# Expert weights of a token tile captured early, and a last tile with its own way out

## The chip, the cores and the metric

One core of a Trainium2 chip runs the whole program. The metric is the device time of one execution in microseconds, and the lower the better. The core has five engines with queues of their own: TensorE (PE in the profile, its weight loads PEld), VectorE (DVE), ScalarE (ACT), GpSimd (POOL) and SyncE (SP). They meet only at semaphores. DMAs are issued from the queues of SP, ACT and POOL.

## The reference

64 sequences of 32 tokens (2048 tokens, width 512) go through three layers, each added to its own input after a layer norm: a causal cross-attention to a context, a self-attention, and a mixture of experts. The change is in the third:

```python
logits = jnp.einsum('gsd,de->gse', router_input, router_logits.astype(dtype))
probs = jax.nn.softmax(logits32, axis=-1)
_, choices = jax.lax.approx_max_k(logits32, k=k)          # k = 2 of 8 experts
...
weights = probs / renorm
...
gate_out = jax.lax.ragged_dot(sorted_xs, w_gate.astype(dtype), group_sizes=tokens_per_expert)
gate_out = gate_out.reshape(gate_out.shape[0], 2, H)
activation = jax.nn.gelu(gate_out[:, 0, :]) * gate_out[:, 1, :]
expert_outputs = jax.lax.ragged_dot(activation, linear.astype(dtype), group_sizes=tokens_per_expert)
...
out = expert_outputs[xs_reverse_argsort].reshape((G, S, k, -1))
out = jnp.einsum('blkd,blk->bld', out, combine_weights, preferred_element_type=out.dtype)
```

## The kernel before

The attentions run first, in a block of their own. `mixture_of_experts` then normalises the tokens, routes them, and writes rows of 512 inputs and 8 expert weights each to `xn_dram` in DRAM. From there on it works in **tiles**: 128 rows that share one expert. A table made on the chip says which rows belong to tile `s` and where each expert's tiles end. Every expert has at least two tiles; here there are 35 in all, and one more is gathered and not used.

Each engine has its own program over the tiles, written out by hand; `over_tiles` calls `first` for the first tile of an expert and a loop over `following` for the others. Nothing is scheduled by a tool, so the order in a queue is the order of the code. For tile `s`:

- POOL `gather(s)` copies a column of row numbers to `place_in` (L1258) and gathers the rows into the single buffer `xg` by an indirect DMA (L1263). It may overwrite `xg` once PE has turned the tile before (`t1_full`) and DVE has taken that tile's expert weights out of `xg` (`captured`).
- PE `turn_inputs(s)` (L1368) transposes `xg` into PSUM; ACT (`xgt_hi`, L1479) and DVE `inputs_low` (`xgt_lo`, L1699) take it out in a high and a low part.
- PE `project_gate` (12 matmuls, L1381 to L1383), then the turn of the activations of tile `s - 1` (L1374), `project_up` (12), `turn_inputs(s + 1)`, and `project_down` of tile `s - 1` (12). `project_gate` waits for `xgt_lo` of its tile.
- ACT and DVE make the gelu: ACT squares the gate (L1483), DVE `cubic` (`moe_poly`, L1704) and `times_gate` (L1708), ACT tanh (L1491), DVE `gelu` (`half_gelu`, L1713), DVE `activate` (L1727), which multiplies with `up` and with the row's weight `half_weight`. DVE `capture` (L1719) writes `half_weight` for the next tile from the last 8 columns of `xg`. There is one `half_weight`, so `capture(s + 1)` waits until `activate(s)` has read it.
- ACT `rows_out` (L1497) copies the result from PSUM to the single buffer `y`, once POOL says by `y_free` that the last scatter has landed. POOL `scatter` (L1271 copies row numbers to `place_to`, L1274 is the indirect DMA) adds `y` to rows of the output.

In the first tile of experts 1 to 6 DVE and ACT also split the next expert's gate and up weights, and in every first tile the expert's own down weights, into high and low parts (`moe_ew`, L1454 and L1544), two chunks of 512 KB ahead of `inputs_low` and four behind `capture`. SP loads the chunks after, each as soon as its buffer has been split. These first tiles are called boundaries below.

At the end of the block each engine's queue runs a DRAIN instruction (L1057) and reports; POOL collects the reports and releases the others. POOL's own queue comes there after the line `pool.wait_ge(added, 16 * before_last + 32)`, which waits for the last scatter.

Of the kernel before, what the change touches and what calls it, by code (L numbers as in the profile page):

```python
# [20 lines left out]
P = 128  # L21
# [1010 lines left out]
def mixture_of_experts(nc, mem, experts, route_consts, xn_dram, out_dram):  # L1032
# [24 lines left out]
    with ExitStack() as ctx:  # L1057
        def sb(name, shape, dt=F32):
            return mem["next"]("moe_" + name, shape, dt)
# [4 lines left out]
        def sem(name):  # L1064
            return ctx.enter_context(nc.semaphore("moe_" + name))
# [33 lines left out]
        xgt_hi, xgt_lo = sb("xgt_hi", [P, KC, P], F32R), sb("xgt_lo", [P, KC, P], F32R)  # L1099
        poly, inner, half_gelu, act_sb = sb("poly", [P, D]), sb("inner", [P, D]), sb("half_gelu", [P, D]), sb("act", [P, D])  # L1100
        at_hi, at_lo = sb("at_hi", [P, KC, P], F32R), sb("at_lo", [P, KC, P], F32R)
        y = sb("y", [P, D])


        xnt = (dn_raw, sb("xnt", [P, KC, D]))
# [24 lines left out]
        gate_full, up_full, squared_gate = sem("gate_full"), sem("up_full"), sem("squared_gate")  # L1130
        poly_done, inner_done, tanh_done, gelu_done, act_done = (
            sem("poly_done"), sem("inner_done"), sem("tanh_done"), sem("gelu_done"), sem("act_done"))
        captured = sem("captured")
        t2_full, t2_hi, t2_lo = sem("t2_full"), sem("t2_hi"), sem("t2_lo")
        y_full, y_done, y_free = sem("y_full"), sem("y_done"), sem("y_free")
        pool_hold, act_hold, pe_hold, dve_hold, sp_hold = sem("pool_hold"), sem("act_hold"), sem("pe_hold"), sem("dve_hold"), sem("sp_hold")
# [46 lines left out]
        def _(sp):  # L1183
# [14 lines left out]
            def load_down(e, split=None):  # L1198
                for chunk in range(CH_DN):
                    if split is not None:  # L1200
                        sp.wait_ge(split_lo, split + chunk + 1)
                        sp.sem_inc(sp_hold, 1)
                    load(dn_raw, dn_in, e * (3 * KC) + NP2, chunk)
# [26 lines left out]
            with sp.Fori(0, E - 2) as e:  # L1230
                load_gate_up(e + 2, chunks_before(e))
                load_down(e + 1, chunks_before(e) + CH_GU)
            load_down(E - 1, chunks_before(E - 2) + CH_GU)

        @block.gpsimd
        def _(pool):
# [54 lines left out]
                following(s)  # L1291
                scatter(s - 3)
            scatter(before_last)
            scatter(before_last + 1)
            pool.wait_ge(added, 16 * before_last + 32)
            pool.sem_inc(pool_hold, 1)

        @block.tensor
# [132 lines left out]
        def _(act):  # L1431
# [90 lines left out]
            inputs_high(0)  # L1522
            count = over_tiles(act, first, following)
            activations_high(count)
            rows_out(count)

        @block.vector
        def _(dve):
# [185 lines left out]

            def capture(s):

                at_least(dve, act_done, s)
                dve.sem_inc(dve_hold, 1)
                dve.tensor_scalar(half_weight[:, :], xg[:, D:D + E], 0.5, None, ALU.mult).then_inc(captured, 1)  # L1719

            def activate(s, e):

                dve.wait_ge(gelu_done, s + 1)
                dve.wait_ge(up_full, s + 1)
                dve.wait_ge(captured, s + 1)
                dve.sem_inc(dve_hold, 1)
                dve.scalar_tensor_tensor(act_sb[:, :], half_gelu[:, :], half_weight[:, bass.ds(e, 1)], up[:, :],  # L1727
                                         ALU.mult, ALU.mult).then_inc(act_done, 1)
# [5 lines left out]
            def first(s, e, u):  # L1734
                zeroth, last = (isinstance(e, int) and e == n for n in (0, E - 1))
                cubic(s)
                times_gate(s)
                if not zeroth:
                    activations_low(s)
                if not last:  # L1740
                    gate_up_low(e + 1, 1 - u, range(CH_GU // 2))
                inputs_low(s + 1)
                gelu(s)
                activate(s, e)
                capture(s + 1)
                if not last:
                    gate_up_low(e + 1, 1 - u, range(CH_GU // 2, CH_GU))
                down_low(e, u)

            def following(s, e, u):  # L1750
                activations_low(s)
                cubic(s)
                times_gate(s)
                gelu(s)
                inputs_low(s + 1)
                activate(s, e)
                capture(s + 1)

            gate_up_low(0, 0, range(CH_GU // 2, CH_GU))
            inputs_low(0)  # L1760
            capture(0)
            count = over_tiles(dve, first, following)
            activations_low(count)

# [147 lines left out]
```

## Time and profile before

| | before |
|---|---|
| median of 3 runs | 1116.95 us (1116.1 to 1116.99) |
| the profiled execution | 1117.42 us, of which the span of the trace is 1115.7 us |
| PE busy | 1037.7 us, 93% of the span, 9672 instructions |
| DVE busy | 639.3 us, 57%, 1163 instructions |
| ACT busy | 311.1 us, 28% |
| POOL busy | 138.1 us, 12%, 172 instructions |
| the tile loop | begins at about 757 us; granted clock of PE 1.00 in 812 to 1050 us |

Busy times are sums over one engine, and engines work beside each other. PE is the engine with the most work, so time can be had where PE stands idle, and at the two ends of the span. Times of the trace below are counted from the start of the span.

### The profile page before, as it was taken

The numbers are of one execution on the slowest core, as the hardware profiler recorded it, in microseconds if no ns is written. First come the engines' busy times: TensorE is split into PE (matmuls) and PEld (weight loads), VectorE is DVE, ScalarE is ACT, GpSimd is POOL, SyncE is SP. The second block draws the span as 40 slices with busy tenths as digits, with TensorE's granted clock in tenths as the row PEclk, the third lists the DMA queues.
The fourth block names the chain that finished last, engine by engine and source line by source line (L and its number), as shares of the span: only waits on it lengthen the run. The fifth ranks groups of instructions, "written<-read, shape, count | busy, mean of one in ns | idle before, by whom it ended". The sixth has DMA issues, their size and how long they took to land. (4 is left out here: it accounts for less than half of the span.)

```text
span 1115.7 us, 24687 instructions
## 1 busy us (share of the span) xinstructions
PE 1037.7 (93%) x9672; PEld 843.5 (76%) x9673; DVE 639.3 (57%) x1163; ACT 311.1 (28%) x522; POOL 138.1 (12%) x172
## 2 busy tenths in 40 slices
PE   5879999899999999999999998866999999999993
PEld 4768888788887888878888887535878778778882
DVE  4677887664553556444555564786464666465551
ACT  4233344121121112121211111223343445255331
POOL 0000000000000000000000000201333333333431
PEclk9889999999999999999999998986999999999998
DMA  7000030001100110001100110744453664563432
GB/s 258 11 6 8 5 100 2 3 1 58 38 2 2 57 39 1 2 3 56 39 1 1 39 38 2 253 157 137 97 163 60 167 168 89 134 165 57 95 57 38
DMA packets 45122, 72.72 MB, mean 65 GB/s; under 512 B 6400, under 2 KB 14720, under 8 KB 45056
## 3 DMA queue, kind: packets, MB, share of 16 engines
q1 hardware_dynamic: 28544, 43.53, 11.6%
q0 software_dynamic: 7920, 18.76, 8.8%
q10 hardware_dynamic: 8592, 9.44, 2.7%
q8 instruction: 54, 0.88, 0.3%
q14 instruction: 12, 0.10, 0.0%
HBM read 53.56 MB, written 18.16 MB: 64 GB/s over the span
## 5 line engine op out<-in xcount | busy, mean ns | idle before, releaser
L739 PE MATMUL proj<-xt_hi,sa_wq_hi 128*128 128x512 f32 x256 | 101.7, 397 | 0.0
L740 PE MATMUL proj<-xt_lo,sa_wq_hi 128*128 128x512 f32 x256 | 99.8, 390 | 0.1
L741 PE MATMUL proj<-xt_hi,sa_wq_lo 128*128 128x512 f32 x256 | 99.7, 389 | 0.0
L739 PE MATMUL proj<-sa_wo_hi,sa_ot_hi 128*128 128x512 f32 x240 | 97.6, 407 | 0.0
L740 PE MATMUL proj<-sa_wo_lo,sa_ot_hi 128*128 128x512 f32 x240 | 94.3, 393 | 0.0
L741 PE MATMUL proj<-sa_wo_hi,sa_ot_lo 128*128 128x512 f32 x240 | 94.3, 393 | 0.0
L917 DVE TENSOR_TENSOR sa_qt<-proj,consts 128x512 f32<-128x512 f32 x64 | 44.1, 689 | 84.4 <-PE proj L741 84.4
L925 DVE TENSOR_TENSOR x<-proj,x 128x512 f32<-128x512 f32 x64 | 43.6, 682 | 67.5 <-PE proj L741 67.5
L1732 DVE TENSOR_TENSOR moe_at_lo<-moe_turn,moe_at_hi 128x512 fp32r<-128x512 f32 x35 | 24.1, 688 | 83.8 <-ACT moe_at_hi L1487 83.8
L735 POOL TENSOR_TENSOR rstd<-var,rsqrt_power 128x4 f32<-128x4 f32 x3 | 3.4, 1117 | 473.9 <-DVE var L966 473.9
L1381 PE MATMUL moe_gate<-moe_ew,moe_xgt_hi 128*128 128x512 f32 x140 | 57.0, 407 | 3.9 <-DVE moe_half_gelu L1713 2.2
L1274 POOL DMA_INDIRECT out_dram<-moe_y,moe_place_to x35 | 56.9, 1625 | 30.1 <-POOL moe_place_to L1271 30.1
L1263 POOL DMA_INDIRECT moe_xg<-xn_dram,moe_place_in x36 | 40.9, 1136 | 152.0 <-DVE moe_half_weight L1719 138.5
L1381 PE MATMUL moe_down<-moe_ew,moe_at_hi 128*128 128x512 f32 x140 | 58.0, 415 | 1.7 <-DVE moe_at_lo L1732 1.7
L1381 PE MATMUL moe_up<-moe_ew,moe_xgt_hi 128*128 128x512 f32 x140 | 58.0, 414 | 0.0
L1382 PE MATMUL moe_gate<-moe_ew,moe_xgt_hi 128*128 128x512 f32 x140 | 56.7, 405 | 0.0
L1383 PE MATMUL moe_gate<-moe_ew,moe_xgt_lo 128*128 128x512 f32 x140 | 56.7, 405 | 0.0
L739 PEld LDWEIGHTS proj<-xt_hi,sa_wq_hi 128*128 128x128 f32 x256 | 48.0, 188 | 11.4
L741 PEld LDWEIGHTS proj<-xt_hi,sa_wq_lo 128*128 128x128 f32 x256 | 48.1, 188 | 10.5 <-issue 0.3
L1383 PE MATMUL moe_down<-moe_ew,moe_at_lo 128*128 128x512 f32 x140 | 55.3, 395 | 0.0
L1382 PE MATMUL moe_up<-moe_ew,moe_xgt_hi 128*128 128x512 f32 x140 | 55.3, 395 | 0.0
L1382 PE MATMUL moe_down<-moe_ew,moe_at_hi 128*128 128x512 f32 x140 | 55.3, 395 | 0.0
(247 smaller groups left out, 2371.3 us busy)
## 6 DMA issues: line engine op xcount, KB each, us to landing
moe_gu_raw<-experts_dram SPq DMA_DIRECT2D x32, 512.0 KB, 4.1
moe_dn_raw<-experts_dram SPq DMA_DIRECT2D x16, 512.0 KB, 6.1
out_dram<-x SPq DMA_DIRECT2D x4, 1024.0 KB, 4.3
x<-x_dram SPq DMA_DIRECT2D x1, 3584.0 KB, 14.6
raw<-aq_dram ACTq DMA_DIRECT2D x3, 1024.0 KB, 5.1
raw<-ao_dram ACTq DMA_DIRECT2D x3, 1024.0 KB, 5.2
xn_dram<-x SPq DMA_DIRECT2D x3, 1024.0 KB, 12.5
raw<-xq_dram ACTq DMA_DIRECT2D x4, 256.0 KB, 6.0
```

Source lines behind the costliest of these rows:

```text
L735: pool.tensor_tensor(rstd3[:, some], var3[:, some], mem["rsqrt_power"][:, :], ALU.pow).then_inc(ln3_rstd, 1)
L739: pe.matmul(out, lhs_hi, rhs_hi, start=first, stop=False)
L740: pe.matmul(out, lhs_hi, rhs_lo, start=False, stop=False)
L741: return pe.matmul(out, lhs_lo, rhs_hi, start=False, stop=last)
L917: dve.tensor_tensor(to.rearrange("p (b s) -> p b s", s=SEQ), proj[:, (n + 1) % 2, :].rearrange("p (b s) -> p b s", s=SEQ), cos[:, None, :] ...
L925: dve.tensor_tensor(tile, proj[:, t % 2, :], tile, ALU.add).then_inc(proj_out, 1)
L1263: pool.indirect_dma_start(xg[:, :], None, xn_dram, bass.IndirectOffsetOnAxis(ap=place_in[:, :], axis=0), bounds_check=last, oob_is_err=Tru ...
L1274: pool.indirect_dma_start(out_dram, bass.IndirectOffsetOnAxis(ap=place_to[:, :], axis=0), y[:, :], None, bounds_check=last, oob_is_err=Tru ...
L1381: pe.matmul(to, lhs_hi[:, c, :], piece[:, 0, :], start=(c == 0), stop=False)
L1382: pe.matmul(to, lhs_hi[:, c, :], piece[:, 1, :], start=False, stop=False)
L1383: mm = pe.matmul(to, lhs_lo[:, c, :], piece[:, 0, :], start=False, stop=(c == KC - 1))
L1732: dve.tensor_tensor(at_lo[:, :, :], turn[:, 1, :, :], at_hi[:, :, :].bitcast(F32), ALU.subtract).then_inc(t2_lo, 1)
```

## The change

The weights of the next tile are captured into a second place, `half_weight_next`, right after `inputs_low`; a new DVE instruction, `move_weight`, copies them to `half_weight` where the capture stood. `gather` waits for the capture as before. In `following` the capture passes one DVE instruction (`activate`), in `first` two (`gelu` and `activate`). The last tile gets its own output buffer `y_last`, its own row numbers `place_last` and its own semaphores; ACT no longer waits for `y_free` there, POOL makes the row numbers before it waits for the result, and it is SP that waits for this scatter at the end of the block. POOL waits for the last but one scatter.

```diff
-        y = sb("y", [P, D])
+        y, y_last, place_last = sb("y", [P, D]), sb("y_last", [P, D]), sb("place_last", [P, 1], U32)
+        half_weight_next = sb("half_weight_next", [P, E])
...
             load_down(E - 1, chunks_before(E - 2) + CH_GU)
+            sp.wait_ge(last_added, 16)
...
             scatter(before_last)
-            scatter(before_last + 1)
-            pool.wait_ge(added, 16 * before_last + 32)
+
+            pool.tensor_copy(place_last[:, :], slot_row[:, bass.ds(column(before_last + 1), 1)]).then_inc(last_placed, 1)
+            pool.wait_ge(last_placed, 1)
+            pool.wait_ge(y_last_done, 1)
+            pool.indirect_dma_start(out_dram, bass.IndirectOffsetOnAxis(ap=place_last[:, :], axis=0), y_last[:, :], None,
+                                    bounds_check=last, oob_is_err=True, compute_op=ALU.add).then_inc(last_added, 16)
+            pool.wait_ge(added, 16 * before_last + 16)
             pool.sem_inc(pool_hold, 1)
...
             activations_high(count)
-            rows_out(count)
+            act.wait_ge(y_full, count)
+            act.activation(y_last[:, :], down[:, :], ACT.Copy).then_inc(y_last_done, 1)
...
             def capture(s):
 
+                at_least(dve, weight_moved, s)
+                dve.sem_inc(dve_hold, 1)
+                dve.tensor_scalar(half_weight_next[:, :], xg[:, D:D + E], 0.5, None, ALU.mult).then_inc(captured, 1)
+
+            def move_weight(s):
+
+                dve.wait_ge(captured, s + 1)
                 at_least(dve, act_done, s)
                 dve.sem_inc(dve_hold, 1)
-                dve.tensor_scalar(half_weight[:, :], xg[:, D:D + E], 0.5, None, ALU.mult).then_inc(captured, 1)
+                dve.tensor_copy(half_weight[:, :], half_weight_next[:, :]).then_inc(weight_moved, 1)
...
                 inputs_low(s + 1)
+                capture(s + 1)
                 gelu(s)
                 activate(s, e)
-                capture(s + 1)
+                move_weight(s + 1)
...
                 gelu(s)
                 inputs_low(s + 1)
+                capture(s + 1)
                 activate(s, e)
-                capture(s + 1)
+                move_weight(s + 1)
```

On DVE, in the first tile of an expert inside the loop over experts, the rows of the program before are these (the waits of an instruction stand in brackets):

```order
L1699 TENSOR_TENSOR moe_xgt_lo<-moe_turn,moe_xgt_hi 128x512 [waits moe_t1_hi]
L1713 SCALAR_TENSOR_TENSOR moe_half_gelu<-moe_inner,moe_gate 128x512 [waits moe_tanh_done]
L1727 ISA [waits moe_captured,moe_gelu_done,moe_up_full]
L1727 SCALAR_TENSOR_TENSOR moe_act<-moe_half_gelu,moe_half_weight,moe_up 128x512
L1719 TENSOR_SCALAR moe_half_weight<-moe_xg 128x8 [waits moe_act_done]
L1542 REGISTER_ALU
L1544 TENSOR_TENSOR moe_ew<-moe_gu_raw,moe_ew 128x2x512 [waits moe_split_hi]
```

At the same place the changed program has:

```order
L1708 TENSOR_TENSOR moe_xgt_lo<-moe_turn,moe_xgt_hi 128x512 [waits moe_t1_hi]
L1728 TENSOR_SCALAR moe_half_weight_next<-moe_xg 128x8 [waits moe_weight_moved]
L1722 SCALAR_TENSOR_TENSOR moe_half_gelu<-moe_inner,moe_gate 128x512 [waits moe_tanh_done]
L1743 ISA [waits moe_weight_moved,moe_gelu_done,moe_up_full]
L1743 SCALAR_TENSOR_TENSOR moe_act<-moe_half_gelu,moe_half_weight,moe_up 128x512
L1735 COPY moe_half_weight<-moe_half_weight_next 128x8 [waits moe_captured,moe_act_done]
L1551 REGISTER_ALU
L1553 TENSOR_TENSOR moe_ew<-moe_gu_raw,moe_ew 128x2x512 [waits moe_split_hi]
```

The read of `xg` moved up by two instructions, and a copy of 128x8 came in ahead of the weight splits.

On POOL, at the end of its program, the last tile stood so before, behind the scatter of the last but one:

```order
L1274 DMA out_dram<-moe_y,moe_place_to 2176x512 [waits moe_placed]
L46 REGISTER_ALU
L1269 REGISTER_ALU [waits moe_added]
L1254 ISA [waits moe_y_done]
L1254 TENSOR_LOAD moe_table
L1254 ISA x2
L1271 ISA
L1271 COPY moe_place_to<-moe_slot_row 128x1
L1274 DMA out_dram<-moe_y,moe_place_to 2176x512 [waits moe_placed]
L1295 REGISTER_ALU
L1057 UNCONDITIONAL_BRANCH [waits moe_added]
```

In the changed program it stands so:

```order
L1277 DMA out_dram<-moe_y,moe_place_to 2176x512 [waits moe_placed]
L1257 ISA
L1257 TENSOR_LOAD moe_table
L1257 ISA x2
L1298 ISA
L1298 COPY moe_place_last<-moe_slot_row 128x1
L1301 DMA out_dram<-moe_y_last,moe_place_last 2176x512 [waits moe_y_last_done,moe_last_placed]
L1303 REGISTER_ALU
L1057 UNCONDITIONAL_BRANCH [waits moe_added]
```

The wait for the scatter before (`added`) went from ahead of the last tile's row numbers to the end of the program, the wait for ACT went behind the row numbers, and the wait for the last scatter is no longer on POOL.

## Rows read from the trace of the kernel before

**Rows 1.** The page: its span, and the chain that ended last by line.

```profile
span 1115.7 us, 24687 instructions
...
DMA moe_xg<-xn_dram,moe_place_in 3%; PE moe_gate L1381 3%; PE moe_gate L1383 3%; PE moe_gate L1382 3%; PE moe_down L1383 2%; PE moe_down L1382 2%; PE moe_down L1381 2%; PE moe_up L1382 2%; PE moe_up L1381 2%; PE moe_up L1383 2%; DVE moe_ew L1544 1%; PE moe_turn L1368 1%; PE moe_turn L1374 1%; PE moe_gate L1315 1%; DVE moe_ew L1585 1%
```

**Rows 2.** PE's waits from 640 us on: total us, times, longest us.

```profile
PE moe_turn L1368 <- DMA moe_xg<-xn_dram,moe_place_in: 10.2, 6, 5.8
...
PE moe_gate L1381 <- DVE moe_half_gelu L1713: 2.2, 1, 2.2
...
PE moe_gate L1381 <- DVE moe_xgt_lo L1699: 0.3, 1, 0.3
```

**Rows 3.** PE around the boundary of expert 1: start us, us, engine, line, operation.

```profile
827.66 0.66 PE L1368 MATMUL moe_turn<-consts,moe_xg 128*128 128x128 f32 x4 [0.71 <-DMA moe_xg<-xn_dram,moe_place_in]
...
830.95 0.39 PE L1381 MATMUL moe_gate<-moe_ew,moe_xgt_hi 128*128 128x512 f32 x1
```

**Rows 4.** DVE in the same stretch.

```profile
815.14 0.43 DVE L1704 TENSOR_SCALAR moe_poly<-moe_poly 128x512 f32<-128x512 f32 x1 [3.90 <-ACT moe_poly L1483]
...
819.67 0.68 DVE L1713 SCALAR_TENSOR_TENSOR moe_half_gelu<-moe_inner,moe_gate 128x512 f32<-128x512 f32 x1
820.63 0.75 DVE L1727 SCALAR_TENSOR_TENSOR moe_act<-moe_half_gelu,moe_half_weight,moe_up 128x512 f32<-128x512 f32 x1 [0.28 <-DVE moe_half_gelu L1713]
821.53 0.17 DVE L1719 TENSOR_SCALAR moe_half_weight<-moe_xg 128x8 f32<-128x8 f32 x1
...
826.90 0.68 DVE L1704 TENSOR_SCALAR moe_poly<-moe_poly 128x512 f32<-128x512 f32 x1
...
829.61 0.69 DVE L1699 TENSOR_TENSOR moe_xgt_lo<-moe_turn,moe_xgt_hi 128x512 fp32r<-128x512 f32 x1
```

**Rows 5.** POOL in the same stretch.

```profile
822.61 1.32 POOL L1263 DMA_INDIRECT moe_xg<-xn_dram,moe_place_in  x1 [6.02 <-DVE moe_half_weight L1719]
...
826.15 1.71 POOL L1274 DMA_INDIRECT out_dram<-moe_y,moe_place_to  x1 [0.86 <-POOL moe_place_to L1271]
```

**Rows 6.** DVE and PE at the boundary of expert 6.

```profile
1038.50 0.68 DVE L1699 TENSOR_TENSOR moe_xgt_lo<-moe_turn,moe_xgt_hi 128x512 fp32r<-128x512 f32 x1
...
1039.34 0.47 PE L1381 MATMUL moe_gate<-moe_ew,moe_xgt_hi 128*128 128x512 f32 x1 [0.26 <-DVE moe_xgt_lo L1699]
```

**Rows 7.** Instructions of line L1263, the gather, all 36.

```profile
DMA to landing us min/median/max: 3.3/3.4/5.4
```

**Rows 8.** DMA issues from 820 to 830 us: count, us to landing.

```profile
moe_xg<-xn_dram,moe_place_in POOLq DMA_INDIRECT x1, 5.0
out_dram<-moe_y,moe_place_to POOLq DMA_INDIRECT x1, 8.0
```

**Rows 9.** PE, ACT and POOL at the end of the span.

```profile
1094.63 0.40 PE L1383 MATMUL moe_down<-moe_ew,moe_at_lo 128*128 128x512 f32 x1
...
1099.75 0.40 PE L1383 MATMUL moe_down<-moe_ew,moe_at_lo 128*128 128x512 f32 x1
...
1095.17 0.60 ACT L1497 ACTIVATE moe_y<-moe_down 128x512 f32<-128x512 f32 x1 [2.30 <-PE moe_down L1383]
...
1102.46 0.60 ACT L1497 ACTIVATE moe_y<-moe_down 128x512 f32<-128x512 f32 x1 [6.20 <-POOLq L1268]
...
1097.66 1.58 POOL L1274 DMA_INDIRECT out_dram<-moe_y,moe_place_to  x1 [0.86 <-POOL moe_place_to L1271]
...
1104.91 1.57 POOL L1274 DMA_INDIRECT out_dram<-moe_y,moe_place_to  x1 [0.81 <-POOL moe_place_to L1271]
```

**Rows 10.** Line L1274 from 1095 us on: the last two scatters.

```profile
DMA to landing us min/median/max: 4.6/4.6/4.7
```

**Rows 11.** Line L1057, the block's end: operation, count, ns min/median/max, start us.

```profile
L1057 POOLq DRAIN  x1: 5871/5871/5871, 1109.6 to 1109.6; - x1
L1057 SPq EVENT_SEMAPHORE  x1: 17/17/17, 1115.6 to 1115.6; - x1
```

**Rows 12.** Line L1806, the end of the block before, in the same form.

```profile
L1806 POOLq DRAIN  x1: 1114/1114/1114, 702.1 to 702.1; - x1
```

More of the change, by code:

```diff
@@ L1132, in mixture_of_experts @@
             sem("poly_done"), sem("inner_done"), sem("tanh_done"), sem("gelu_done"), sem("act_done"))
-        captured = sem("captured")
+        captured, weight_moved = sem("captured"), sem("weight_moved")
+        y_last_done, last_placed, last_added = sem("y_last_done"), sem("last_placed"), sem("last_added")
         t2_full, t2_hi, t2_lo = sem("t2_full"), sem("t2_hi"), sem("t2_lo")
@@ L1724, in activate @@
                 dve.wait_ge(up_full, s + 1)
-                dve.wait_ge(captured, s + 1)
+                dve.wait_ge(weight_moved, s + 1)
                 dve.sem_inc(dve_hold, 1)
@@ L1761, in _ @@
             capture(0)
+            move_weight(0)
             count = over_tiles(dve, first, following)
```

## The prediction, made before the changed kernel ran

> **What bounds the kernel now.** I read the page first: the span is 1115.7 us, and on the chain that ended last PE's matmuls take almost all of the places, with one stranger among them, the gather DMA of `xg`, at 3% [rows 1]. So PE sets the time wherever it is not made to wait, and the question is which of its waits the change touches. PE's waits in the tile loop are few [rows 2]. It waited six times for the gather, 10.2 us in all. The longest, 5.8 us, is the very first gather, which starts when the routing is done and which the change does not move. That leaves 10.2 - 5.8 = 4.4 us over five waits. They lie at the boundaries of experts 1 to 5; the reader sees the first of them at 827.66 us [rows 3]. In the other tiles PE never waits for a gather, so there an earlier capture is worth nothing.
>
> Then the timelines of DVE and POOL at that boundary, to see what the gather waited for: the capture begins at 821.53 us and takes 0.17 [rows 4], and the gather starts at 822.61, 0.91 us after the capture's end, having idled 6.02 us for it [rows 5]. The turn starts at 827.66 [rows 3], 5.05 us after the gather's start; the DMA view says 5.0 to landing there against a median of 3.4 over all gathers [rows 7, 8], as the weight chunks are being loaded at the same time.
>
> Last the end of the span. PE's last matmul starts at 1099.75 us, but ACT copies its result only at 1102.46, after 6.20 us of idling that ended with POOL's queue (the scatter before had to land), and the last scatter starts at 1104.91 [rows 9]. Its data lands 4.6 us later [rows 10], at 1109.5. After that stands a single thing: POOL's DRAIN, from 1109.6 us on, for 5.87 us, and the release at 1115.6 [rows 11]. The drain of POOL at the end of the earlier block, where POOL had issued no DMA, took 1.11 us [rows 12].
>
> **The change part by part: the boundaries.** The capture takes the place in DVE's row at which `gelu` stood, 819.67 us instead of 821.53 [rows 4]. At expert 1 it ends at 819.84, the gather starts 0.91 later at 820.75, and with its 5.05 us the rows would be there at 825.8, when PE would have to have them at 827.66 - 0.71 = 826.95 at the earliest [rows 3]. The five waits for the gather vanish. But PE does not get all of it, because something else is late next: the gate of the following tile needs `xgt_lo`, and DVE, which splits six chunks of weights in that tile, is behind. The reader sees it at expert 6, where no gate and up chunks are loaded any more and PE does not wait for the gather: `xgt_lo` starts at 1038.50 and the gate at 1039.34, 0.84 later, after a wait of PE [rows 6]. At expert 1 DVE's `xgt_lo` starts at 829.61 [rows 4], so the gate could have started at 830.45 at the earliest; it did at 830.95 [rows 3]. Of the loss there only 0.50 us is the gather's own. In the sum: PE's five waits are 4.4 us, the wait that DVE imposes on its own is the 0.26 of expert 6 [rows 6], and 4.4 - 5 x 0.26 = 3.1 us can come back.
>
> What the extra instruction costs: DVE runs one operation more per tile. In most tiles DVE idles 3.90 us ahead of `moe_poly` [rows 4] and the copy is free; without that cover it would be paid in every tile. At the boundaries DVE is the late engine and it is paid. The trace has no copy of 128x8; the nearest row is the capture, 0.17 us [rows 4]. Below, it is nothing: DVE idles 0.28 us between `gelu` and `activate` [rows 4], though the capture comes ahead of that. Above, the copy and POOL's gather can meet: `moe_poly` took 0.68 us at 826.90, beside POOL's scatter issue (826.15, 1.71 us), and 0.43 us at 815.14 [rows 4, 5], so meeting an issue on POOL costs 0.25, in all 0.42. I take 0.17, the row it is nearest to. It is paid at the boundaries of experts 1 to 6, and once more in expert 0, where PE waits 2.2 us for `half_gelu` [rows 2], ahead of which the capture now stands: 7 x 0.17 = 1.2 us. In expert 7 no weights are split ahead of the capture. So the boundaries give 3.1 - 1.2 = 1.9 us, between 3.1 - 7 x 0.42 = 0.2 and 3.1.
>
> When `moe_poly` began at 826.90, the scatter's issue still had 826.15 + 1.71 - 826.90 = 0.96 us to run, and it lost 0.25 of them [rows 4, 5]: beside a DMA's issue DVE is slowed, not stopped. The Trainium skill, SBUF — State Buffer, section "SBUF: two separate sides", says that a one-source DVE operation in a two-port mode and a GpSimd instruction exclude each other, the one that comes later standing still until the other is through. By that rule the copy would wait out the gather's issue and the whole sum would be 5.4 us instead of 8.0 (rival 2 works it out from rows); the trace does not bear it out at this place.
>
> **The end.** ACT needs no `y_free` for `y_last`. In the tile before, ACT's copy started at 1095.17, 0.54 us after the start of PE's last matmul at 1094.63 [rows 9]; so now 1099.75 + 0.54 = 1100.29, ending at 1100.89. The row numbers are made before that: the scatter before is issued by 1097.66 + 1.58 = 1099.24, which leaves 1.6 us, and before they took from ACT's end at 1103.06 to 1104.91 less the last 0.81 [rows 9], 1.0 us. So POOL only waits for ACT. From a producer's end to the start of an indirect DMA the rows show 0.81 us after a copy [rows 9] and 0.91 after the capture; I take 0.91. The last scatter starts at 1101.80 instead of 1104.91, 3.1 us earlier, and lands at 1106.4.
>
> Behind it POOL now waits for the scatter before, which landed at 1097.66 + 4.6 = 1102.3, so nothing holds it: the issue ends at 1101.80 + 1.57 = 1103.4 and the drain starts about 0.1 later, at 1103.5, with the last transfer still in flight. If it takes its 5.87 us it ends at 1109.4 instead of 1115.5. SP's wait ends at 1106.4, inside the drain, so it costs nothing; it would set the end if the drain were under 2.9 us. The end gives 1115.5 - 1109.4 = 6.1 us. That is the part I know least. The drain began in the trace when every transfer had landed, so its 5.87 us are no wait for data; they look like work for what POOL has issued, and such work can go on beside the last transfer. But a drain that only begins its work when the last transfer is in would start at 1106.4: only the 3.1 us would stay.
>
> **Sum.** 1.9 + 6.1 = 8.0 us. The profiled execution took 1117.42 us, 1.7 more than its span; with 8.0 less it is 1109.4. It lies 0.47 above the median of the three runs, 1116.95, and for the median I forecast 1116.95 - 8.0 = 1109.0. About 0.2%, 2.2 us, is what a measurement of this kernel can tell from no change.
>
> **The rivals.**
> 1. The drain starts its count when the last scatter has landed: 1.9 + 3.1 = 5.0 us, 1112.0. For it: no row shows a drain beside a transfer in flight. Against it: a drain that waited for transfers alone would have taken next to nothing at 1109.6.
> 2. The copy waits out the gather's issue on POOL. At expert 1 the copy is ready at 821.53 + 0.17 = 821.70; the gather would hold POOL from 820.75 for up to 1.32 us [rows 5], to 822.07: 0.37 us more at seven places, 2.6 us. The boundaries then lose 0.7, and the time is 1116.95 - 6.1 + 0.7 = 1111.6. The rule of the Trainium skill's page SBUF — State Buffer, named above, is this rival.
> 3. DVE's backlog is smaller than I read it: the scatter issues meet `moe_poly` no more, 0.25 less at six boundaries; 3.1 + 1.5 - 1.2 + 6.1 = 9.5 us, 1107.5. The order on POOL shifts, but ACT's result, on which the scatter waits, does not come earlier, which speaks against it.
> 4. The drain beside a transfer takes longer by what it starts earlier, so that at the end the change does not do what it says: only the 1.9 us, 1115.1, no change that can be told.
> 5. Slower: the gather, 1.9 us earlier, meets the first two weight chunks and takes longer. After the turn the gate follows 830.95 - 827.66 = 3.29 us later [rows 3], so at expert 1 the gather may take up to 830.95 - 3.29 - 820.75 = 6.9 us before PE is worse off than now; from there each us costs 5. The end's 6.1 us less 0.34 for the copy at the two other places are used up at 6.9 + 5.8 / 5 = 8.1 us, and it is slower by 0.2% at 8.5. At 9 us it would be 1116.95 + 5 x 2.1 + 0.3 - 6.1 = 1121.7. For it: a scatter took 8.0 us in that very stretch [rows 8]. Against it: no gather of 36 took over 5.4 us [rows 7], with the same loads about.
>
> **How the numbers follow.** The forecast has 0.68, rival 1 0.16, rival 2 0.06, rival 3 0.04, rival 4 0.03, rival 5 0.03. The likeliest gives 1109.0; its own bounds are 0.2 and 3.1 us at the boundaries, 1110.7 and 1107.8. The range goes up to rival 1 with a little of its own spread, 1112.5, and down to rival 3, 1107.3. Faster by over 0.2% are the forecast and rivals 1 to 3, 0.94, which I round to 0.93; the same 0.04; slower 0.03.
>
> **What would show it.** In the profile after, PE has no wait for the gather but the first, and at experts 1 to 6 its gate waits for `xgt_lo` by 0.3 to 0.7 us, as it did at expert 6. At the boundaries the gather starts some 1.1 us after the end of `xgt_lo`, and the weight splits some 0.2 us later after it than before. ACT's last copy starts 0.54 us after the start of PE's last matmul (2.71 before), the last scatter 2.05 (5.16), POOL's DRAIN 3.8 (9.9), still with 5.9 us, and the span is near 1107.7. The forecast is wrong if the drain grows by its head start, if PE still waits for gathers at the boundaries, or if DVE's new copy takes more than 0.42 us there.

## The result, and the profile after

The changed kernel took 1107.11 us (median of 4 runs, 1106.51 to 1109.68), beside 1116.96 us for the kernel before on the same chip (4 runs, 1116.1 to 1116.99). The ratio of the two is 0.9923, with a 95% interval of 0.9907 to 0.9939: faster by 0.6 to 0.9%. The forecast was 1109.0 in a range of 1107.3 to 1112.5; the median lies 1.9 us under the forecast and 0.2 us under the range. The profiled execution took 1106.51 us with a span of 1104.8.

Two stretches of the trace hold the change, and they are used for all kernels below. **The loop** is counted from the start of the second tile's gate on PE to the start of the last tile's: 312.71 us before, 309.79 after. **The end** is counted from the start of the last tile's down matmuls to the end of the span: 18.6 before, 12.4 after. That is 2.9 + 6.2 = 9.1 us. The rest of the difference lies ahead of the second tile: the first gate starts at 762.25 us before and at 760.64 after. In kernels whose instructions up to there are the same it started anywhere from 760.6 to 765.2, so one pair of traces says nothing about that part.

PE's waits from 640 us on, in the columns of [rows 2]:

```profile
PE moe_turn L1376 <- DMA moe_xg<-xn_dram,moe_place_in: 6.0, 1, 6.0
...
PE moe_gate L1389 <- DVE moe_half_gelu L1722: 2.2, 1, 2.2
```

Of the six waits for the gather one is left, the first gather of all. The row of `xgt_lo` is gone too, though the gate is still late at the boundaries, as the timelines of expert 1 show. First DVE, in the columns of [rows 4]:

```profile
813.34 0.53 DVE L1713 TENSOR_SCALAR moe_poly<-moe_poly 128x512 f32<-128x512 f32 x1 [3.85 <-ACT moe_poly L1491]
...
817.37 0.68 DVE L1708 TENSOR_TENSOR moe_xgt_lo<-moe_turn,moe_xgt_hi 128x512 fp32r<-128x512 f32 x1
817.97 0.16 DVE L1728 TENSOR_SCALAR moe_half_weight_next<-moe_xg 128x8 f32<-128x8 f32 x1
818.04 0.68 DVE L1722 SCALAR_TENSOR_TENSOR moe_half_gelu<-moe_inner,moe_gate 128x512 f32<-128x512 f32 x1
819.01 0.75 DVE L1743 SCALAR_TENSOR_TENSOR moe_act<-moe_half_gelu,moe_half_weight,moe_up 128x512 f32<-128x512 f32 x1 [0.28 <-DVE moe_half_gelu L1722]
819.89 0.22 DVE L1735 COPY moe_half_weight<-moe_half_weight_next 128x8 f32<-128x8 f32 x1
820.10 2.36 DVE L1553 TENSOR_TENSOR moe_ew<-moe_gu_raw,moe_ew 128x1024 fp32r<-128x1024 f32 x2
...
825.25 0.42 DVE L1713 TENSOR_SCALAR moe_poly<-moe_poly 128x512 f32<-128x512 f32 x1
...
827.70 0.69 DVE L1708 TENSOR_TENSOR moe_xgt_lo<-moe_turn,moe_xgt_hi 128x512 fp32r<-128x512 f32 x1
```

Then POOL, and the turn of PE from `down` to the gate, in the same columns:

```profile
812.55 1.60 POOL L1277 DMA_INDIRECT out_dram<-moe_y,moe_place_to  x1 [0.86 <-POOL moe_place_to L1274]
...
819.05 1.08 POOL L1266 DMA_INDIRECT moe_xg<-xn_dram,moe_place_in  x1 [4.70 <-DVE moe_half_weight_next L1728]
822.11 0.40 POOL L1274 COPY moe_place_to<-moe_slot_row 128x1 uint32 x1 [1.97 <-ACT moe_y L1505]
823.37 1.71 POOL L1277 DMA_INDIRECT out_dram<-moe_y,moe_place_to  x1 [0.86 <-POOL moe_place_to L1274]
```

```profile
828.07 0.40 PE L1391 MATMUL moe_down<-moe_ew,moe_at_lo 128*128 128x512 f32 x1
828.53 0.47 PE L1389 MATMUL moe_gate<-moe_ew,moe_xgt_hi 128*128 128x512 f32 x1
```

And, of the kernel before, two rows of DVE and one of POOL that stand between those of [rows 4, 5]:

```profile
819.07 0.68 DVE L1699 TENSOR_TENSOR moe_xgt_lo<-moe_turn,moe_xgt_hi 128x512 fp32r<-128x512 f32 x1
...
821.75 2.36 DVE L1544 TENSOR_TENSOR moe_ew<-moe_gu_raw,moe_ew 128x1024 fp32r<-128x1024 f32 x2
```

```profile
814.65 1.60 POOL L1274 DMA_INDIRECT out_dram<-moe_y,moe_place_to  x1 [0.86 <-POOL moe_place_to L1271]
```

The gather starts 1.68 us after the start of `xgt_lo` (3.54 before). The gate starts 0.83 us after the second `xgt_lo`, as in [rows 6], and 0.46 after the last `down` matmul, where plain tiles show 0.23; both distances come back at all six boundaries. And the new copy cost nearly nothing: from the first `xgt_lo` to the first weight split behind it are 2.73 us (817.37 to 820.10), before 2.68 (819.07 to 821.75).

The end of the span on PE, ACT and POOL, answering to [rows 9], and the block's end, answering to [rows 11]:

```profile
1095.02 0.40 PE L1391 MATMUL moe_down<-moe_ew,moe_at_lo 128*128 128x512 f32 x1
```

```profile
1095.46 0.60 ACT L1534 ACTIVATE moe_y_last<-moe_down 128x512 f32<-128x512 f32 x1 [3.94 <-PE moe_down L1391]
```

```profile
1096.83 1.57 POOL L1301 DMA_INDIRECT out_dram<-moe_y_last,moe_place_last  x1 [2.12 <-ACT moe_y_last L1534]
```

```profile
L1057 POOLq DRAIN  x1: 6633/6633/6633, 1097.9 to 1097.9; - x1
L1057 SPq COMPARE_BRANCH  x1: 38/38/38, 1101.6 to 1101.6; - x1
...
L1057 SPq EVENT_SEMAPHORE  x1: 17/17/17, 1104.7 to 1104.7; - x1
```

ACT copies 0.44 us after the start of PE's last matmul (2.71 before), the scatter starts 1.81 after it (5.16). The drain's row begins inside the scatter's issue and ends at 1104.52, 6.1 us behind the issue's end and 2.9 behind the landing, which SP sees at 1101.58.

### The profile page after: what moved, and what is told of

It is laid out like the page before. It is cut to its first block and busy times, and to the rows that moved or that the text cites. A ratio compares the mean times of both kernels' runs of the same rounds, so it can differ in the third digit from the quotient of the medians.

```text
span 1104.8 us, 24755 instructions
## 1 busy us (share of the span) xinstructions
PE 1035.7 (94%) x9672; PEld 841.8 (76%) x9673; DVE 641.3 (58%) x1199; ACT 311.2 (28%) x522; POOL 133.8 (12%) x172
## 5 line engine op out<-in xcount | busy, mean ns | idle before, releaser
L1277 POOL DMA_INDIRECT out_dram<-moe_y,moe_place_to x34 | 55.6, 1636 | 29.3 <-POOL moe_place_to L1274 29.3
L741 PEld LDWEIGHTS proj<-xt_hi,sa_wq_lo 128*128 128x128 f32 x256 | 48.1, 188 | 10.7 <-issue 0.5
## 6 DMA issues: line engine op xcount, KB each, us to landing
xn_dram<-x SPq DMA_DIRECT2D x3, 1024.0 KB, 12.4
```

What stands on the lines that cost most here:

```text
L741: return pe.matmul(out, lhs_lo, rhs_hi, start=False, stop=last)
L1277: pool.indirect_dma_start(out_dram, bass.IndirectOffsetOnAxis(ap=place_to[:, :], axis=0), y[:, :], None, bounds_check=last, oob_is_err=Tru ...
```

## The experiments

Each kernel was timed beside the kernel before, and its ratio is to that; the times of different groups come from different chips, so ratios are compared and not medians. 0.001 is 1.1 us. "Loop" and "end" are the two stretches above, from one profiled execution each.

| kernel | median us | ratio, 95% interval | loop us | end us |
|---|---|---|---|---|
| before | | 1 | 312.7 | 18.6 |
| changed | 1107.11 | 0.9923 (0.9907 to 0.9939) | 309.8 | 12.4 |
| 1 capture alone | 1116.63 | 0.9977 (0.9965 to 0.9990) | 309.7 | 19.1 |
| 2 end alone | 1111.91 | 0.9947 (0.9929 to 0.9965) | 313.2 | 12.3 |
| 3 POOL waits too | 1110.91 | 0.9943 (0.9925 to 0.9961) | 309.7 | 15.5 |
| 4 a drain before the end | 1107.44 | 0.9909 (0.9888 to 0.9930) | 309.7 | 10.9 |
| 5 a drain in each tile | 1142.39 | 1.0216 (1.0199 to 1.0233) | 345.1 | 10.8 |
| 6 one drain in the loop | 1107.7 | 0.9899 (0.9881 to 0.9916) | 309.7 | 11.5 |
| 7 late split | 1105.09 | 0.9885 (0.9867 to 0.9902) | 306.8 | 12.5 |
| 8 four more operations | 1110.7 | 0.9938 (0.9922 to 0.9953) | 310.9 | 12.4 |
| 9 drains at rest | 1109.36, one run | | 310.8 | 13.6 |
| 10 gather held | 1111.81 | 0.9951 (0.9937 to 0.9965) | 313.9 | 12.3 |
| 11 late split and a drain | 1103.45 | 0.9877 (0.9857 to 0.9898) | 307.8 | 11.2 |
| 12 the drain moved | 1104.92 | 0.9877 (0.9861 to 0.9894) | 307.6 | 11.5 |

### 1 and 2: the two halves by themselves

Kernel 1 is the changed kernel with the old end, on POOL as shown and on SP and ACT with it:

```diff
-            pool.tensor_copy(place_last[:, :], ...
-            pool.wait_ge(y_last_done, 1)
...
+            scatter(before_last + 1)
+            pool.wait_ge(added, 16 * before_last + 32)
...
```

> The early capture and its copy alone, with the old end. Theory (all of the 3.1 us of the boundaries came back and the copy cost nothing net): 3.1 us under the kernel before, about 1113.8; the first five boundaries show second-to-third-gate periods of 9.6 to 9.8 us instead of 10.2 to 10.6, and from the start of PE's last down matmul of 1.1e3 us to the span's end it still takes about 18.5 us as before. Rival (the copy costs 0.17 us at seven places, as the prediction had it): 1.9 us, about 1115.0.

Kernel 2 is the changed kernel with the old capture and without the copy:

```diff
-                capture(s + 1)
                 activate(s, e)
-                move_weight(s + 1)
+                capture(s + 1)
...
```

> The last tile's own buffer, row numbers and SP's wait alone, with the capture where it was. Theory: 6.1 us under the kernel before, about 1110.8; the five waits of PE for the gather and the boundary periods of 10.2 to 10.6 us are back, POOL's last DRAIN begins about 1 us behind the last scatter's issue and takes 5.9 to 6.6 us. Rival (part of the gain at the end hangs on the earlier capture, or the difference between the two programs' medians beyond 3.1 + 6.1 us belongs to the change): 6.7 us or more, or 5 or less.

The ratios give 2.6 us (1.1 to 3.9) for the first and 5.9 us (3.9 to 7.9) for the second; together 8.5, which is what the ratio of the whole change gives, 8.6. So the halves add up, within these intervals, and nothing shows that one leans on the other. The loop of kernel 1 is 3.0 us shorter than before, and the end of kernel 2 6.2 us. In kernel 2 the waits of PE that the capture took away are back:

```profile
PE moe_turn L1376 <- DMA moe_xg<-xn_dram,moe_place_in: 10.1, 6, 5.9
...
PE moe_gate L1389 <- DVE moe_xgt_lo L1708: 0.3, 1, 0.3
```

The loop of the kernel before was thus seen twice, at 312.7 and, in kernel 2, at 313.2 us, and the loop with the early capture at 309.7 to 309.8 in five traces: the gain is 2.9 to 3.5 us. That speaks for the theory and against the 1.9 of the prediction. The ratio of kernel 1 alone would not have told them apart.

### 10: the copy without the early gather

```diff
-                at_least(pool, captured, s)
+                at_least(pool, weight_moved, s)
```

> The changed kernel, with the gather waiting for the copy of the weights instead of their capture, so that it starts about as late as in the kernel before, while the copy and its place in DVE's row stay. Theory (what came back at the boundaries is the gather's start alone): the five waits of PE for the gather are back, the second-to-third-gate periods of the first five boundaries are 10.1 to 10.6 us, and the time is about 3 us over the changed kernel's, 1110. Rival (part of it came from the new order on DVE, that is, from the capture not standing behind the activation): the periods come back only in part, and the time is 1 to 2 us over the changed kernel's.

```profile
PE moe_turn L1376 <- DMA moe_xg<-xn_dram,moe_place_in: 10.9, 6, 5.9
```

```profile
822.91 1.31 POOL L1266 DMA_INDIRECT moe_xg<-xn_dram,moe_place_in  x1 [6.06 <-DVE moe_half_weight L1735]
```

The five waits return (10.9 - 5.9 = 5.0 us), the loop takes 313.9 us, and the ratio is 3.1 us above the changed kernel's. The early start of the gather is what brought the loop's gain, all of it; with the copy and without the early start the loop is 1.2 us longer than before, and 0.7 longer than in kernel 2. Part of that is the gather's again: at expert 1 it starts 3.61 us after `xgt_lo` (822.91 - 819.30), beside 3.54 in the kernel before, and PE waits 5.0 us for the five gathers in place of 4.4. What the rest is was not traced.

### 8: what a small operation of DVE costs there

```diff
                 inputs_low(s + 1)
+                for i in range(4):
+                    dve.tensor_scalar(four[:, i, :], xg[:, D:D + E], 0.5, None, ALU.mult)
                 capture(s + 1)
```

> The changed kernel with four more operations like the capture (128x8, written to a place that nobody reads) ahead of the capture in each expert's first tile. Theory (DVE is the late engine there, and a small operation costs the 0.07 us by which it moves the next one, not its duration of 0.17): 0.28 us more at each of the boundaries of experts 0 to 6, 2.0 us in all over the changed kernel. Rival (it costs its duration, as the prediction had it): 0.68 us at each, 4.8 in all. Rival (DVE is not the late engine): no change.

DVE in the first tile of expert 1:

```profile
821.09 0.38 DVE L1761 TENSOR_SCALAR moe_four<-moe_xg 128x8 f32<-128x8 f32 x4
821.38 0.16 DVE L1729 TENSOR_SCALAR moe_half_weight_next<-moe_xg 128x8 f32<-128x8 f32 x1
821.45 0.68 DVE L1723 SCALAR_TENSOR_TENSOR moe_half_gelu<-moe_inner,moe_gate 128x512 f32<-128x512 f32 x1
```

Five operations of 0.16 us each move `half_gelu` by 821.45 - 821.09 = 0.36 us, 0.07 for each: a small operation with no wait of its own starts before the row of the one ahead has ended. The loop is 1.1 us longer than in the changed kernel and the first tile 0.5 (10.99 against 10.47, a period that varied from 9.8 to 10.7 in the other kernels, so this part is weak); the ratio gives 1.7. The theory had 2.0 and the prediction's price 4.8. The times alone leave the 0.3 us between this and the theory open, but the rows decide: the duration is not the price.

### 7: is DVE what is late now?

The gate and up chunks 2 and 3 are split by DVE in the second tile of an expert. ScalarE still does its part of the six chunks in the first tile, the down chunks first, and SP loads them in that order; of the edit only DVE's part is shown:

```diff
             def first(s, e, u):
...
                 move_weight(s + 1)
-                if not last:
-                    gate_up_low(e + 1, 1 - u, range(CH_GU // 2, CH_GU))
                 down_low(e, u)
...
+            def second(s, e, u):
+                following(s, e, u)
+                if not (isinstance(e, int) and e == E - 1):
+                    gate_up_low(e + 1, 1 - u, range(CH_GU // 2, CH_GU))
```

> The changed kernel with two of the six weight chunks that are split in an expert's first tile moved to its second tile (the gate and up chunks 2 and 3, on DVE, behind that tile's other work; ScalarE and SP take the down chunks ahead of them). Theory (what is left of the boundaries' loss is DVE's backlog): DVE has 2.3 us less to do between two of PE's gates, the periods at the boundaries of experts 1 to 6 fall from 9.56 to 9.96 us to about 9.3, and the time is 2 to 3 us under the changed kernel's. Rival (PE's gate waits there for something else, the gather or ScalarE): the periods stay at 9.6 to 9.9.

The periods from the second to the third gate of experts 1 to 6 fell from 9.57, 9.96, 9.56, 9.70, 9.56 and 9.70 us to 9.22 to 9.26, and the loop is 3.0 us shorter. DVE now waits for ScalarE at the same place, where it had been late:

```profile
821.04 2.36 DVE L1556 TENSOR_TENSOR moe_ew<-moe_dn_raw,moe_ew 128x1024 fp32r<-128x1024 f32 x2
824.02 0.69 DVE L1752 TENSOR_TENSOR moe_at_lo<-moe_turn,moe_at_hi 128x512 fp32r<-128x512 f32 x1 [0.62 <-ACT moe_at_hi L1498]
```

So the backlog of weight splits is what held PE at the boundaries behind the change, as the prediction said (what the new order of ScalarE and SP does by itself was not tried), and this version is faster than both kernels: 0.9885.

### 3: the drain behind the landing

```diff
             pool.wait_ge(added, 16 * before_last + 16)
+            pool.wait_ge(last_added, 16)
```

> The changed kernel, with POOL too waiting for the last scatter to land before the block ends, so that its drain cannot begin earlier. Theory (the drain is work of a fixed size that now runs beside the last transfer, and sets the end): the drain starts when the scatter has landed, about 3.2 us later than in the changed kernel, takes 5.9 us, and the time is 2.5 to 3.2 us over the changed kernel's, about 1110. Rival (the drain is only as long as the transfer that is left, and SP's wait sets the end): the drain gets shorter by what it starts later, and the time does not change.

```profile
L1057 POOLq DRAIN  x1: 5871/5871/5871, 1101.6 to 1101.6; - x1
...
L1057 SPq EVENT_SEMAPHORE  x1: 17/17/17, 1107.6 to 1107.6; - x1
```

The end grows by 3.1 us (the ratio by 2.2). The drain is as long as before the change to the nanosecond [rows 11], though it now begins 3.7 us later than in the changed kernel. So it is work and not a wait for the transfer, and in the changed kernel half of it, 2.9 of 5.87 us, lies beside the transfer.

### 4: a drain ahead of the last but one scatter

```diff
+            pool.drain()
             scatter(before_last)
```

> The changed kernel, with one more drain of POOL put between the loop over tiles and the last but one scatter, where POOL stands idle for 5.8 to 6.6 us. Theory (the drain works off what POOL has issued since its last one, some 70 indirect DMAs, about 0.08 us each): the early drain takes about 5.8 us and is hidden, or delays the last but one scatter by under 1 us; the drain at the end takes under 2 us, SP's wait for the landing sets the end, and the time is about 2.9 us under the changed kernel's, 1104.2. Rival (the drain's 5.9 us are a fixed cost, or belong to the block's end): the drain at the end still takes 5.9 to 6.6 us and the time is the same or longer.

```profile
L1296 POOLq DRAIN  x1: 7687/7687/7687, 1085.2 to 1085.2; - x1
```

```profile
L1057 POOLq DRAIN  x1: 4966/4966/4966, 1100.8 to 1100.8; - x1
L1057 SPq COMPARE_BRANCH  x1: 38/38/38, 1105.6 to 1105.6; - x1
```

The drain at the end starts with the issue of the last scatter (1100.83) and ends at 1105.73, 0.12 us behind SP's sight of the landing: with two DMAs behind the early drain, there is nothing left to work off. But the gain went elsewhere. The early drain lasts until 1092.90 and holds back `y_free`, so ACT's copy of `y` is late, PE's last `down` starts 1.1 us late, and its twelve matmuls take 4.32 us instead of 3.03. ACT's row, PE's wait and the window of those matmuls (PE busy, PEld, DVE, ACT and POOL busy, then the granted clock):

```profile
1093.13 0.60 ACT L1506 ACTIVATE moe_y<-moe_down 128x512 f32<-128x512 f32 x1 [3.40 <-POOLq L1271]
```

```profile
PE moe_down L1390 <- DVE moe_at_lo L1749: 2.8, 1, 2.8
```

```profile
1095.00:1100.00 5.00, 4.32 (x12) 3.15 (x12) 0.00 (x0) 0.56 (x1) 1.79 (x2) 0.71 0.42 52
```

After 2.8 us of standing idle PE went on at the lower of its two clock levels for part of this stretch. From the last tile's gate to the end of the span the kernel saves 0.3 us (23.5 for 23.9) in place of 2.9.

### 5 and 6: the drain in the loop

```diff
                 scatter(s - 3)
+                pool.drain()
```

> The changed kernel with a drain of POOL behind the scatter of every tile in the loop, where POOL then stands idle for some 6 us. Theory (a drain has a fixed part of about 1.1 us and some 0.07 us for each indirect DMA issued since the drain before): each of the 32 drains has two DMAs to work off and is hidden, whether or not it also waits for the scatter to land; the drain at the end has two or three, so that the last landing sets the end, 3.3 us behind the last issue instead of 6.1; the time is 2.8 us under the changed kernel's, about 1104.3. Rival (the early drain of the run before took away the end's work but a drain always costs about 6 us behind an issue): the drains in the loop take 6 us each, delay y_free, and the time is longer by over 10 us.

```profile
L1296 POOLq DRAIN  x32: 5100/5244/8037, 795.5 to 1123.1; - x32
```

```profile
DMA to landing us min/median/max: 4.7/4.9/7.7
```

```profile
PE moe_turn L1377 <- DMA moe_xg<-xn_dram,moe_place_in: 26.3, 23, 3.7
```

The theory fell here, and it fell on a point that it had waved aside ("whether or not it also waits for the scatter to land"). The second row is line L1277, the scatters: a drain lasts until the scatter has landed, 7.7 us after its issue at the boundaries, and no row number of the next gather is made in the meantime. All of the 32 but the first end 0.13 us behind that landing. 23 gathers come too late for PE, 26 us in all. The rival's long drains were right, its reason was not: with 2 DMAs to work off these drains end with the landing. Kernel 6 has one such drain instead of 32:

```diff
+            with pool.Fori(4, 12) as s:
+                following(s)
+                scatter(s - 3)
+            pool.drain()
+            with pool.Fori(12, before_last + 3) as s:
```

> The changed kernel with one drain of POOL in the loop, behind the twelfth gather and the ninth scatter, so that 21 of the 71 indirect DMAs are worked off there and 50 are left for the end. Theory (1.1 us and 0.067 us for each DMA): the early drain takes 2.5 us from the end of the issue, or until the scatter has landed; the drain at the end takes 4.5 us from rest, 4.7 us from the end of the last issue (6.1 in the changed kernel), and the time is 1.4 us under the changed kernel's. Rival (any early drain empties the whole of it, as it would if the cost belonged to something else than the DMAs issued since): the drain at the end is as short as in the run before, 3.3 us from the end of the last issue.

```profile
L1057 POOLq DRAIN  x1: 5762/5762/5762, 1101.6 to 1101.6; - x1
L1057 SPq COMPARE_BRANCH  x1: 38/38/38, 1105.3 to 1105.3; - x1
```

The loop is as long as without it, so the drain was hidden. The last drain ends at 1107.40, 5.26 us behind the end of the last issue: between the 4.7 of the theory and the 6.1 of the changed kernel, and not 3.3. The end is 0.9 us shorter, not 1.4. It goes by the number of DMAs, but by another rule.

### 9: both drains at rest

```diff
+            pool.wait_ge(gathered, 16 * 12)
+            pool.wait_ge(added, 16 * 9)
             pool.drain()
...
+            pool.wait_ge(last_added, 16)
```

> As the run with one drain after the twelfth gather, but POOL first waits, there and at the end, until every transfer that it has issued has landed, so that both drains begin at rest: one behind 21 indirect DMAs, one behind 50. Theory A (1.11 us and 0.067 us for each DMA, 5.87 for 71): they take 2.5 and 4.5 us. Theory B (no fixed part; each DMA costs 0.041 us before the landing and 0.041 behind it, which the ends of the drains behind the landings in the earlier runs fit, 0.1 us with 2 DMAs, 2.1 with 51, 2.9 with 71): 1.7 and 4.2 us. Rival (the drain's length at rest does not go by the DMAs): 5.87 us both.

```profile
L1298 POOLq DRAIN  x1: 1787/1787/1787, 864.5 to 864.5; - x1
```

```profile
L1057 POOLq DRAIN  x1: 4142/4142/4142, 1103.2 to 1103.2; - x1
```

Theory B holds: 1.79 us for 21 DMAs, 4.14 for 50, 5.87 for 71, which is 0.083 to 0.085 us each; a line through the three leaves a fixed part of under 0.1 us. Half of that can lie beside a transfer in flight and half comes behind the landing: the drains that began early ended behind SP's sight of the landing by 0.12 us with 2 DMAs (kernel 4), 2.08 with 50 (kernel 6) and 2.94 with 71 (the changed kernel), which is 0.041 to 0.042 us each for the two larger counts. The 1.1 us of the block before [rows 12], with no DMA, are no fixed part of it.

### 11 and 12: both at once

Kernel 11 is kernel 7 with a drain of POOL behind the loop's run to tile 16; kernel 12 has it two tiles earlier.

```diff
-            with pool.Fori(4, 16) as s:
+            with pool.Fori(4, 14) as s:
...
-            with pool.Fori(16, before_last + 3) as s:
+            with pool.Fori(14, before_last + 3) as s:
```

> The changed kernel with the two weight chunks split in the second tile, and with one drain of POOL behind the sixteenth gather and the thirteenth scatter. Theory (both hold by themselves): the boundaries' periods are 9.25 us, the drain in the loop is hidden, the drain at the end has 42 DMAs left and ends 1.8 us behind the last landing instead of 2.9; the time is 3.0 + 1.1 us under the changed kernel's, about 1103. Rival (the drain in the loop delays a gather on which PE now waits sooner): PE shows a wait for a gather behind it, and the gain of the drain is lost.

> As the run before with the late split and one drain of POOL in the loop, but the drain stands two tiles earlier, behind the fourteenth gather and the eleventh scatter, so that the gather it holds up is one of a plain tile and not of an expert's first. Theory (a drain is hidden where the gather behind it has slack): PE waits for no gather but the first, all periods from the fourth gate on are 9.2 to 9.3 us, the drain at the end has 46 DMAs left and ends 1.9 us behind the last landing, and the time is 3.0 + 1.0 us under the changed kernel's, about 1 us under the run before. Rival (any drain in the loop costs PE about 1 us once PE has no other wait at the boundaries): a wait of about 1 us stands two tiles earlier, and the time is that of the run before.

PE's waits from 770 us on, of kernel 11 and of kernel 12:

```profile
PE moe_turn L1383 <- DMA moe_xg<-xn_dram,moe_place_in: 0.9, 1, 0.9
```

```profile
PE moe_turn L1383 <- DMA moe_xg<-xn_dram,moe_place_in: 0.7, 1, 0.7
```

The drains at the end behave as expected: they end 1.75 us behind the landing with 42 DMAs and 1.92 with 46, again 0.042 us each. Of the 1.2 and 1.0 us that this gives at the end the loop takes back 1.0 and 0.8, in one gather behind the drain, in the plain tile of kernel 12 too. So the rival of kernel 11 was right, and right again in kernel 12, where the theory expected the plain tile to have slack. The ratios, 0.9877 twice, cannot be told from that of kernel 7 (0.9885). By the ratios the three are 4 to 5 us faster than the changed kernel, and what shows in their traces as gained is the late split.

## Why the prediction was right, and where it missed

**The waits at the boundaries.** Right: the five waits vanished, and the gate is bound by `xgt_lo` plus 0.83 us, with periods 0.32 to 0.72 us over the plain 9.24 where the prediction gave 0.3 to 0.7. Kernel 10 shows that the gather's start is the cause, kernel 7 that DVE's backlog is what remains. The 3.1 us that "can come back" did, within what the two traces of the old loop allow: the loop gained 2.9 to 3.5.

**The price of the copy.** Here a term was mis-sized: "7 x 0.17 = 1.2 us" should have been close to nothing. The step took an operation's duration for its price. The row that should have been read is the distance between starts: the capture moved its successor by 0.07 us, and the copy stepped into the capture's old place, with its wait for `act_done` and 0.21 us to the next start where the capture had 0.22. From `xgt_lo` to the first split the two together cost 0.05 us a boundary (2.73 for 2.68), 0.3 us at the six, in place of 1.2. Rival 3 came partly true as well: `moe_poly` of the second tile no longer meets a scatter's issue and takes 0.42 us instead of 0.68 at all six boundaries. In exchange `moe_poly` of the first tile now takes 0.53 us, at 813.34, instead of 0.43. Why is more exact than the prediction had it: not every meeting costs. The row of 0.43 us in [rows 4], at 815.14, lay within a scatter's issue too, from 814.65 on. What the 35 rows of `moe_poly` in each trace show is that one which would end between 1.0 and 1.3 us after the start of a scatter's issue ends 1.32 us after it (813.34 + 0.53 less 812.55), or 1.43 where the issue takes 1.71 (826.90 + 0.68 less 826.15): nine rows before and eight after. The others are not slowed. So "slowed, not stopped" does not fit these rows: the operation is held to a fixed moment of the issue, in one short part of it. What the prediction gave as rival 3's objection, that ACT's result does not come earlier, was no obstacle: before, the late gather's issue itself stood ahead of the scatter on POOL, until 823.93 [rows 5]; now it is over at 820.13. The net of these small terms is about zero, not their sum in either direction; at expert 6, where no gather was late, the period is 9.69 us before and 9.70 after.

**The copy and the gather's issue.** Rival 2 is out. The copy began at 819.89 and took 0.22 us, while the gather's issue ran from 819.05 to 820.13, and the split behind it began at 820.10. In kernel 10, where no issue lies beside it, the copy takes 0.17, but the split starts as long after it, 0.22 us. The rule of the Trainium skill, SBUF — State Buffer, section "SBUF: two separate sides", by which one would stand still until the other is through, does not hold the copy here; whether the copy ran in the two-port mode that the rule speaks of no row shows. It bears on `moe_poly`, which is held at that short stretch of a scatter's issue, but not for the whole of it; no `moe_poly` of the two traces met a gather's.

**The end.** The total was right, 6.2 us for a forecast of 6.1, and its mechanism was right in part: the scatter starts earlier, and some of the drain lies beside its transfer. The step that all of the 5.87 us can run there was wrong. The truth lies between it and rival 1: not all of the drain's work can lie beside the transfer. Half of it, 2.94 us, had to wait for the landing. The forecast agreed because the other half, as long, just fits into the 3.2 us from the issue's end to the landing. That the size came out to 0.1 us is luck of these 71 DMAs. With fewer DMAs that reading is too short: by it the drain of kernel 6 would end 0.1 + 4.14 us behind its last issue, the 4.14 from kernel 9, and it ended 5.26 behind. Rival 4, a drain longer by its head start, is out: its row is longer by 0.76 us, of which 0.51 lie inside the issue (1097.89 to 1098.40).

**What was not in the sum.** The two stretches give 9.1 us and the medians differ by 9.9; the ratio, whose interval is 6.8 to 10.4 us, holds both. What is over was not traced to the change. It is also why the median lies under the range: of the 1.9 us between forecast and median the loop explains 1.0 (2.9 for 1.9) and the end 0.1, and 0.7 to 0.8 lie outside the two stretches.

## What to carry to other kernels

Price a small operation by what it moves the next start, and read that from two neighbouring rows, not from its duration. A drain that stands at a program's end is read together with what its queue has issued since the last one: the same queue with fewer indirect DMAs ends sooner, but a drain put earlier costs the wait for whatever is in flight there. When one wait at a place is removed, look at once for the engine that was late beside it; here it was worth as much again.

## What the runs showed of the hardware

- POOL's drain took 0.083 to 0.085 us for each indirect DMA issued since the last drain, at rest (1.79, 4.14 and 5.87 us for 21, 50 and 71), and where it began before the last landing it ended 0.041 to 0.042 us for each behind it (42, 46, 50 and 71).
- A drain of POOL with 2 DMAs to work off ended 0.13 us behind the landing of the scatter in flight, which came 4.9 us after its issue in the median and 7.7 where weights were being loaded.
- Operations of 128x8 on DVE that took 0.16 us each started 0.07 us apart.
- A `moe_poly` on DVE that would have ended between 1.0 and 1.3 us behind the start of a scatter's issue on POOL ended at 1.32, or 1.43 where the issue took 1.71: it took 0.49 to 0.72 us instead of 0.42, in 17 rows of two traces, and at no other place of a scatter's issue.
- PE ran its last twelve matmuls in 4.32 us instead of 3.03 after a wait of 2.8 us (1.7 in the changed kernel), with a granted clock of 0.71 in that stretch.
